# VectorE's order in a decoder layer's software pipeline: x1's sum and the rotation ahead of the statistics of x2 and x1

## The chip, the cores and the metric

The kernel runs on one core of one Trainium2 chip. The metric is the device time of one execution in microseconds (us). The engines are TensorE (PE, its weight loads PEld), VectorE (DVE), ScalarE (ACT), GpSimd (POOL) and SyncE (SP, which only issues transfers here). Each engine works through its own instructions in the order in which they are written; the engines meet only at semaphores.

## What is computed

A decoder layer over 128 sequences of 64 tokens, width 128, 16 heads of 8, all in fp32. In short, with `ln` a layer norm without gains:

```
x1 = x  + self_attention(ln(x))          # rotated queries and keys, causal softmax
y  = ln(x1) + cross_attention(ln(x1))    # linear scores, no softmax: values . keys first
x2 = x1 + ln(y) * gain + bias
x3 = x2 + expert(ln(x2))                 # one of 8 experts per token, the one of largest affinity
```

The third line's norm has its own gain and bias. The affinities of a token to the 8 experts are worked out from the same products as y; the expert's block (128 to 512 to 128 with a relu) runs on rows that were sorted by expert.

## The kernel before, in words

The 8192 tokens are cut into 32 groups of 256 tokens (two tiles of 128 rows each). A software pipeline runs rounds: in each round an engine does one step of several groups at once, and `stage(g, back, op)` means "do `op` for the group that is `back` rounds behind this engine's newest". VectorE's list in `one(g)` has 27 such stages, GpSimd's 12. The order within a round is written out by hand in each engine's `one(g)`, and an engine that waits holds up all that stands behind it. Behind the 36 rounds of VectorE come the 71 expert blocks, which are started while the last four groups drain; there the order is written out apart from `one(g)`, in `second_residual` and the lines around it.

The steps that this text speaks of, by their lines in the profile, in a round's order:

- VectorE: `weighted_turned` and `inverse` (L1416, L1423: the attention's sums turned, and one over the softmax's sums, `rd`), `row_max` twice (L1395), `turned_back` (L1429), `x2_sum` (L1478), `scaled_scores` (L1491, tile `tm`), `max_by_head` (L1406, tile `shift`), `affinities` (L1500, `af`), `stats_x2` (`stat_R`), `x1_sum` (L1439, tile `x`), `stats_x1` (`stat_T`, result `mv_T`), `rotate` (L1375, four instructions into `t1_`, `t2_`, printed `t__0`, `t__1`), `largest` (L1508, `best`), `y_sum` (L1466). All statistics are made by a helper whose lines are L1259 (two) and L1262 (two).
- GpSimd: `divide` (L1878), `std_y` (L1909, L1910, L1913; the last is called pow2 here, tile `sc`), `max_low` (L1870, the maxima's low half), `std_x` (L1851, L1853), `scatter_rows` (L1958, two transfers), `std_x1` (L1889 to L1894; needs `mv_T`, gives `mr`), `std_x2` (L1926 to L1930), `gain` (L1918), `rotated` (L1863, the rotation's second half, `qk`), `offset_x1` (L1901) and three small ones.
- ScalarE: `norm_x1` (L1082, needs `mr`), `squares` (L1109), `values` (L1031, `vau`), `x_turned` (L1021).
- TensorE: `max_rows` (L709, needs GpSimd's `max_low`; VectorE's `max_by_head` needs it), `projected` (L778, x1's sum needs it), `weighted` (L747). `weighted` writes the PSUM bank from which the rotation reads the queries and keys, so it waits for the rotation's last instruction: in the table of banks its line is `"weighted": [(dv_f, "k2", 2), ...]`.

VectorE's `x2_sum` begins with waits for GpSimd, the third of which is for pow2 of its own group:

```
wait(dv, po_t, g.n, "x1b")
wait(dv, po_t, g.n, "zg")
wait(dv, po_t, g.n, "pow2")
```

and GpSimd's `std_x1` with the wait `wait(po, dv_t, g.n, "a1")`, for the second instruction of L1262 on x1. GpSimd's list stands one round behind VectorE's: a group's `std_y` is in GpSimd's round i and its `x2_sum` in VectorE's round i + 1, and so is `stats_x1` in VectorE's round i + 1 ahead of `std_x1` in GpSimd's round i.

Of the kernel before, what the change touches and what calls it, by code (L numbers as in the profile page):

```python
# [144 lines left out]
def decoder_kernel(nc, x, ctx, mask, wself, wcross, bcol, brow, cent, w1t, lngb, b1c, w2t, b2r,  # L145
# [17 lines left out]
    with es:  # L163
# [251 lines left out]
        def stage(g, back, op, *args):  # L415

            if g.back(back).within(NG):
                op(g.back(back), *args)
# [834 lines left out]
        def _(dv):  # L1253
# [348 lines left out]
            def one(g):  # L1602
                stage(g, 5, weighted_turned)
                stage(g, 5, inverse)
                stage(g, 4, row_max, 0)
                stage(g, 4, row_max, 1)
                stage(g, 8, place)
                stage(g, 8, own_rank)
                stage(g, 5, turned_back)
                stage(g, 8, slots)  # L1610
                stage(g, 8, counted)
                stage(g, 8, slot_numbers)
                stage(g, 8, alpha)
                stage(g, 7, x2_sum)
                stage(g, 7, scaled_scores)
                stage(g, 4, max_by_head)
                stage(g, 7, affinities)
                stage(g, 7, stats_x2)
                stage(g, 5, x1_sum)
                stage(g, 5, stats_x1)  # L1620
                stage(g, 2, rotate)
                stage(g, 7, largest)
                stage(g, 6, y_sum)
                stage(g, 7, largest_at)
                stage(g, 2, partners)
                stage(g, 7, first_of_them)
                stage(g, 7, choose)
                stage(g, 0, stats_x)
                stage(g, 4, own_head)
# [49 lines left out]
            def setup(i):  # L1679
# [21 lines left out]
                v.tensor_scalar(pen[:, :], pen[:, :], 0.0, 1.0, ALU.mult, ALU.add).then_inc(s_mask, 1)  # L1701

            rounds(one, NG + 4, early=setup)


# [397 lines left out]
```

## Time and profile before

| what | value |
| --- | --- |
| median of 3 runs | 604.79 us (603.96 to 604.82) |
| the profiled execution's own time | 599.73 us |
| its span, first to last instruction | 597.9 us |
| busy share of the span | PE 90%, DVE 85%, ACT 76%, POOL 71% |
| mean granted TensorE clock | 0.992 of full speed |

The profiled execution is 5.06 us shorter than the median of the other runs, and its span 1.83 us shorter than its own time. Busy shares are means over the whole span; the pipeline's rounds fill it up to about 431 us, the expert blocks the rest.

### The profile page before, as it was taken

The numbers are of one execution on the slowest core, as the hardware profiler recorded it, in microseconds if no ns is written. First come the engines' busy times: TensorE is split into PE (matmuls) and PEld (weight loads), VectorE is DVE, ScalarE is ACT, GpSimd is POOL, SyncE is SP. The second block draws the span as 40 slices with busy tenths as digits, with TensorE's granted clock in tenths as the row PEclk, the third lists the DMA queues.
The fourth block names the chain that finished last, engine by engine and source line by source line (L and its number), as shares of the span: only waits on it lengthen the run. The fifth ranks groups of instructions, "written<-read, shape, count | busy, mean of one in ns | idle before, by whom it ended". The sixth has DMA issues, their size and how long they took to land.

```text
span 597.9 us, 24881 instructions
## 1 busy us (share of the span) xinstructions
PE 538.0 (90%) x7949; PEld 413.5 (69%) x7949; DVE 510.7 (85%) x1794; ACT 457.0 (76%) x1230; POOL 425.3 (71%) x820
## 2 busy tenths in 40 slices
PE   3798899999999999999999988998879999999994
PEld 2456566666666666666666655665668889999994
DVE  2987889989999999999899999999878778777773
ACT  2866677888777887778887776776578878999993
POOL 3333488888888888888888877877767774554543
PEclk9899999999999999999999999999999999999998
DMA  5421111122321122211121111100211223222220
GB/s 173 60 78 29 29 39 39 55 58 73 87 62 56 57 61 77 84 56 56 56 73 57 39 39 38 39 30 21 77 35 52 65 76 94 79 67 70 68 55 9
DMA packets 55182, 35.35 MB, mean 59 GB/s; under 512 B 14976, under 2 KB 50433, under 8 KB 55056
## 3 DMA queue, kind: packets, MB, share of 16 engines
q1 hardware_dynamic: 50160, 24.44, 15.7%
q0 software_dynamic: 4320, 8.66, 4.4%
q8 instruction: 68, 1.11, 0.8%
q10 hardware_dynamic: 576, 0.66, 0.4%
q14 instruction: 58, 0.48, 0.3%
HBM read 24.46 MB, written 9.74 MB: 57 GB/s over the span
## 4 chain that ended last, share of the span: by engine, by line
PE 58%; DVE 19%; issue 12%; ACT 4%; POOL 2%; SPq 1%; DVEq 1%; DMA 1%; ACTq 0%; POOLq 0%
PE side L944 9%; PE side L747 5%; PE side L808 4%; PE quad L927 4%; PE side L927 4%; PE quad L695 4%; PE side L844 4%; PE side L666 3%; PE side L676 3%; DVE t__1 L1375 2%; PE quad L687 2%; DVE t__0 L1375 2%; PE quad L728 2%; DVE stat_T L1259 2%; DVE x L1439 2%
## 5 line engine op out<-in xcount | busy, mean ns | idle before, releaser
L1990 POOL DMA_INDIRECT out<-yo,rb x71 | 69.9, 984 | 58.1 <-DVE yo L1758 52.4
L1042 ACT ACTIVATE ex<-qk,cf 128x512 f32<-128x512 f32 x128 | 81.9, 714 | 0.0
L944 PE MATMUL side<-w,hT 128*128 x568 | 76.7, 278 | 4.7 <-DVE yb L1753 3.4
L1958 POOL DMA_INDIRECT expert_rows<-pay,sli x64 | 65.3, 1020 | 19.5 <-issue 15.6
L1395 DVE TENSOR_REDUCE mx<-quad 128x16 f32<-128x1024 f32 x64 | 74.5, 1206 | 3.1 <-PE quad L695 1.9
L944 PEld LDWEIGHTS side<-w,hT 128*128 128x128 f32 x568 | 69.0, 192 | 7.0 <-issue 6.6
L1058 ACT ACTIVATE prob<-quad 128x1024 f32<-128x1024 f32 x64 | 62.0, 1021 | 7.4 <-PE quad L733 5.6
L747 PE MATMUL side<-prob,vau 128*32 128x64 f32 x2048 | 41.4, 222 | 12.9 <-issue 6.6
L747 PEld LDWEIGHTS side<-prob,vau 128*32 128x32 f32 x2048 | 32.2, 109 | 19.9 <-issue 14.9
L1155 ACT COPY w1b<-w 128x512 f32 x71 | 43.5, 615 | 0.2 <-issue 0.2
L1538 DVE TENSOR_SCALAR xh<-rb 128x128 f32<-128x128 f32 x71 | 25.2, 356 | 20.1 <-issue 19.6
L1074 ACT COPY kv<-side 128x512 f32<-128x512 f32 x32 | 18.7, 585 | 29.8 <-PE side L808 29.8
L1021 ACT COPY xT<-side 128x256 f32<-128x256 f32 x32 | 11.9, 372 | 38.7 <-PE side L657 38.7
L927 PE MATMUL quad<-xhT,w1b 128*128 128x128 f32 x288 | 38.3, 276 | 0.0
L927 PE MATMUL side<-xhT,w1b 128*128 128x128 f32 x280 | 37.2, 276 | 0.0
L666 PE MATMUL side<-xT,ws 128*128 128x256 f32 x128 | 36.0, 405 | 1.1 <-issue 0.7
L1082 ACT ACTIVATE xn<-x,mr,rs_T 128x128 f32<-128x128 f32 x64 | 28.1, 486 | 11.4 <-POOL mr L1894 10.7
L728 PE MATMUL quad<-ex,qk 32*64 32x256 f32 x1024 | 35.8, 387 | 0.9 <-DVE vau L1302 0.9
L695 PE MATMUL quad<-ex,qk 32*64 32x256 f32 x1024 | 36.1, 389 | 0.0
L1031 ACT COPY vau<-side 64x256 f32<-64x256 f32 x64 | 23.4, 366 | 16.2 <-PE side L747 13.8
L927 PEld LDWEIGHTS quad<-xhT,w1b 128*128 128x128 f32 x288 | 35.3, 193 | 0.1
L1133 ACT ACTIVATE xhT<-quad,gb 128x128 f32<-128x128 f32 x71 | 32.9, 465 | 2.8 <-PE quad L910 2.7
(241 smaller groups left out, 1651.1 us busy)
## 6 DMA issues: line engine op xcount, KB each, us to landing
rb<-expert_rows SPq DMA_DIRECT2D x71, 68.0 KB, 1.8
xin<-in_x SPq DMA_DIRECT2D x32, 128.0 KB, 2.5
cin<-in_ctx SPq DMA_DIRECT2D x32, 128.0 KB, 3.3
xr<-in_x SPq DMA_DIRECT2D x32, 128.0 KB, 2.2
w<-in_w1t SPq DMA_DIRECT2D x8, 256.0 KB, 3.6
w<-in_w2t SPq DMA_DIRECT2D x8, 256.0 KB, 3.5
out<-yo,rb POOLq DMA_INDIRECT x71
expert_rows<-pay,sli POOLq DMA_INDIRECT x64, 2.7
```

The costliest lines, as they stand in the source:

```text
L666: last = mm(BANK["queries_keys"][:, i * TG:(i + 1) * TG], w, xT[g.par][:, :], start=True, stop=True)
L695: last = mm(quad[64 * b:64 * b + 64, r_, 256 * j:256 * j + 256], qk[g.par][strip, 0, own], ex[g.par][strip, :, 1, own], start=False, stop= ...
L728: mm(quad[64 * b:64 * b + 64, r_, 256 * j:256 * j + 256], qk[g.par][strip, 1, own], ex[g.par][strip, :, 0, own], start=j == 0, stop=False, ...
L747: last = mm(to[32 * i:32 * i + 32, j, :, r_, :], vau[g.par][:, j, 4 * r_ + i, :], prob[g.par][:, r_, (4 * j + i) * SQ:(4 * j + i + 1) * SQ ...
L927: last = mm(HT[u][c // 2][:, (c % 2) * P:(c % 2 + 1) * P], w1b[u][:, c * P:(c + 1) * P], xhT[u][:, :], start=True, stop=True)
L944: last = mm(YB(b)[:, 0:D], hT[u][:, c, :], w2[:, bass.ds(e, 1), c, :], start=c == 0, stop=c == FC - 1)
L1042: act(ex[g.par][:, i, :, :].rearrange("p a t -> p (a t)"), qk[g.par][:, :, :].rearrange("p a t -> p (a t)"), ACT.Copy, scale=own4[:, i:i + ...
L1058: act(prob[g.par][:, 2 * h_:2 * h_ + 2, :], quad[:, 2 * h_:2 * h_ + 2, :], ACT.Exp).then_inc(*ac_a.done(f"e{h_}"))
L1155: cp(w1b[u][:, :], w1[:, bass.ds(e, 1), :].rearrange("p e f -> p (e f)")).then_inc(*ffn["act_w1"].done("act_w1"))
L1395: v.tensor_reduce(mx[g.par][:, 2 * h_:2 * h_ + 2, :], quad[:, 2 * h_:2 * h_ + 2, :].rearrange("p r (h k) -> p r h k", k=SQ), AX.X, ALU.max ...
L1958: v.indirect_dma_start(out=rows, out_offset=bass.IndirectOffsetOnAxis(ap=sli[g.par][:, j:j + 1], axis=0), in_=pay[g.par][:, j, :], in_offs ...
L1990: v.indirect_dma_start(out=o_rows, out_offset=bass.IndirectOffsetOnAxis(ap=number, axis=0), in_=yo[b.c % 4][:, :], in_offset=None, bounds_ ...
```

## The change

In VectorE's list `x1_sum` and `rotate` now stand directly behind `affinities`, and `stats_x2` and `stats_x1` behind them. Nothing else is touched: no instruction is added or taken away, the waits in each step are the same, and the lists of the other engines and the drain are as they were.

```
                 stage(g, 7, affinities)
+                stage(g, 5, x1_sum)
+                stage(g, 2, rotate)
                 stage(g, 7, stats_x2)
-                stage(g, 5, x1_sum)
                 stage(g, 5, stats_x1)
-                stage(g, 2, rotate)
                 stage(g, 7, largest)
```

On VectorE, in a round in which all these stages have a group (VectorE's rounds 7 to 33, 27 of them), the piece of the order between the maxima's product `shift` and `best`; `stat_R` is x2's, `stat_T` x1's:

```order
 L1406 TENSOR_TENSOR shift<-side,own_i 64x512
 L1500 TENSOR_REDUCE af<-tm 128x16
-L1259 BN_STATS stat_R<-pay 128x6 x2
-L1262 BN_AGGR pay<-stat_R 128x2 x2
 L1439 TENSOR_TENSOR x_1<-side,xr 128x256
+L1375 SCALAR_TENSOR_TENSOR t__0<-side,bc,cf 128x256 x4
+L1259 BN_STATS stat_R<-pay 128x6 x2
+L1262 BN_AGGR pay<-stat_R 128x2 x2
 L1259 BN_STATS stat_T<-x_1 128x6 x2
 L1262 BN_AGGR mv_T<-stat_T 128x2 x2
-L1375 SCALAR_TENSOR_TENSOR t__0<-side,bc,cf 128x256 x4
 L1508 TENSOR_REDUCE best<-af 128x2
```

The rotation's four instructions move up past both statistics, x1's sum past x2's statistics, and `mv_T` now comes behind the rotation.

On GpSimd nothing moves. These are its rows from pow2 (L1913) of one round to the second instruction behind x1's statistics, the same in both kernels (in brackets the semaphores that a row waits for: `dve_cross_b0` is the piece of x1's statistics, `act_front_hi` the maxima's high half):

```order
L1913 TENSOR_TENSOR sc<-ve_U,half 128x2 [waits pool_cross_eps2]
L1870 TENSOR_TENSOR mt<-mx,mt 128x2x16 [waits act_front_hi,pe_scores_for_max_m]
L1851 TENSOR_SCALAR ve_L<-mv_L 128x2 [waits dve_norm_x_b0,act_norm_x_n]
L1853 TENSOR_TENSOR rs_L<-ve_L,half 128x2 [waits pool_norm_x_eps]
L1958 DMA expert_rows<-pay,sli 66688x136 [waits dve_route_al,dve_route_si,act_route_neg,pool_route_R]
L1958 DMA expert_rows<-pay,sli 66688x136
L1889 TENSOR_SCALAR ve_T<-mv_T 128x2 [waits dve_cross_y1,dve_cross_b0,act_cross_n,pool_cross_eps2]
L1890 TENSOR_SCALAR ng<-mv_T 128x2
```

GpSimd meets x1's statistics at the same place of its own list as before, behind the two scattered transfers; what stands behind that row there (the rest of `std_x1`, then `std_x2`, `gain`, `rotated`, `offset_x1`, three small ones, `divide`, `std_y`) is what leads to the next round's pow2.

## Rows read from the trace of the kernel before

**Rows 1.** The page: busy time, share of the span and instructions of each engine.
```profile
PE 538.0 (90%) x7949; PEld 413.5 (69%) x7949; DVE 510.7 (85%) x1794; ACT 457.0 (76%) x1230; POOL 425.3 (71%) x820
```

**Rows 2.** VectorE in order of time, one round (start, us, line, tile).
```profile
207.75 0.61 DVE L1478 SCALAR_TENSOR_TENSOR pay<-yg,sc,x 128x128 f32<-128x128 f32 x2
...
209.03 0.69 DVE L1406 TENSOR_TENSOR shift<-side,own_i 64x512 bf16<-64x512 f32 x1 [0.55 <-PE side L709]
...
209.88 0.48 DVE L1259 BATCH_NORM_STATS2 stat_R<-pay 128x6 f32<-128x128 f32 x2
...
210.60 0.42 DVE L1439 TENSOR_TENSOR x<-side,xr 128x256 f32<-128x256 f32 x1
...
211.46 0.30 DVE L1262 BATCH_NORM_AGGREGATE mv_T<-stat_T 128x2 f32<-128x6 f32 x2
211.68 1.64 DVE L1375 SCALAR_TENSOR_TENSOR t__0<-side,bc,cf 128x256 f32<-128x256 f32 x4
213.24 0.16 DVE L1508 TENSOR_REDUCE best<-af 128x2 f32<-128x16 f32 x1
```

**Rows 3.** TensorE in order of time, the same round.
```profile
208.68 0.23 PE L709 MATMUL side<-ident_b,mt 128*32 128x64 bf16 x4
...
208.97 0.61 PE L778 MATMUL side<-wop,ont 128*128 128x128 f32 x4
...
213.46 0.65 PE L747 MATMUL side<-prob,vau 128*32 128x64 f32 x32 [0.44 <-DVE t__0 L1375]
```

**Rows 4.** GpSimd in order of time, from pow2 of that round to pow2 of the next.
```profile
206.73 0.71 POOL L1913 TENSOR_TENSOR sc<-ve_U,half 128x2 f32<-128x2 f32 x1
...
211.95 0.22 POOL L1889 TENSOR_SCALAR ve_T<-mv_T 128x2 f32<-128x2 f32 x1 [0.18 <-DVE mv_T L1262]
...
215.81 1.27 POOL L1863 TENSOR_TENSOR qk<-t__0 128x512 f32<-128x512 f32 x1
217.05 0.73 POOL L1901 TENSOR_TENSOR x<-x,br 128x256 f32<-128x256 f32 x1
...
218.19 0.78 POOL L1878 TENSOR_TENSOR on<-ot,rd 128x128 f32<-128x128 f32 x2
...
219.37 0.71 POOL L1913 TENSOR_TENSOR sc<-ve_U,half 128x2 f32<-128x2 f32 x1
```

**Rows 5.** GpSimd in order of time, up to VectorE's round 35, without a rotation.
```profile
420.55 0.23 POOL L1889 TENSOR_SCALAR ve_T<-mv_T 128x2 f32<-128x2 f32 x1 [0.41 <-DVE mv_T L1262]
...
426.71 0.70 POOL L1913 TENSOR_TENSOR sc<-ve_U,half 128x2 f32<-128x2 f32 x1
...
431.30 0.23 POOL L1889 TENSOR_SCALAR ve_T<-mv_T 128x2 f32<-128x2 f32 x1 [0.73 <-DVE mv_T L1262]
```

**Rows 6.** VectorE in order of time, its round 35, behind that pow2.
```profile
427.62 0.61 DVE L1478 SCALAR_TENSOR_TENSOR pay<-yg,sc,x 128x128 f32<-128x128 f32 x2 [0.33 <-POOL sc L1913]
...
428.38 0.69 DVE L1406 TENSOR_TENSOR shift<-side,own_i 64x512 bf16<-64x512 f32 x1
...
430.81 0.30 DVE L1262 BATCH_NORM_AGGREGATE mv_T<-stat_T 128x2 f32<-128x6 f32 x2
```

**Rows 7.** GpSimd in order of time, L1889 in VectorE's rounds 7 and 28 (21 rounds between).
```profile
71.53 0.22 POOL L1889 TENSOR_SCALAR ve_T<-mv_T 128x2 f32<-128x2 f32 x1 [3.27 <-DVE mv_T L1262]
...
338.52 0.22 POOL L1889 TENSOR_SCALAR ve_T<-mv_T 128x2 f32<-128x2 f32 x1 [0.24 <-DVE mv_T L1262]
```

**Rows 8.** VectorE in order of time, x1's statistics in its rounds 30 to 33.
```profile
366.00 0.30 DVE L1262 BATCH_NORM_AGGREGATE mv_T<-stat_T 128x2 f32<-128x6 f32 x2
...
380.01 0.30 DVE L1262 BATCH_NORM_AGGREGATE mv_T<-stat_T 128x2 f32<-128x6 f32 x2
...
393.13 0.30 DVE L1262 BATCH_NORM_AGGREGATE mv_T<-stat_T 128x2 f32<-128x6 f32 x2
...
406.33 0.30 DVE L1262 BATCH_NORM_AGGREGATE mv_T<-stat_T 128x2 f32<-128x6 f32 x2
```

**Rows 9.** ScalarE in order of time, the round of rows 2.
```profile
215.41 0.76 ACT L1031 COPY vau<-side 64x256 f32<-64x256 f32 x2 [0.39 <-PE side L747]
217.41 0.37 ACT L1021 COPY xT<-side 128x256 f32<-128x256 f32 x1 [1.24 <-PE side L657]
```

**Rows 10.** Stretches: length, busy us (instructions) of the engines, PE's granted clock, DMA.
```profile
19.00:20.00 1.00, 1.00 (x7) 1.00 (x6) 1.00 (x4) 1.00 (x3) 0.29 (x1) 0.50 0.00 0
...
55.00:71.00 16.00, 13.17 (x213) 9.23 (x211) 13.77 (x37) 9.57 (x25) 7.05 (x15) 1.00 0.10 28
...
203.17:215.81 12.64, 12.01 (x212) 8.45 (x210) 11.69 (x43) 10.00 (x28) 11.02 (x24) 1.00 0.24 70
```

**Rows 11.** TensorE's L666: duration min/median/max in ns.
```profile
L666 PE MATMUL side<-xT,ws x128: 379/379/634, 11.8 to 402.3; 128*128 128x256 f32 x128
```

## The prediction

> **What bounds the kernel now.** I began with the page's busy shares [rows 1]: TensorE and VectorE are both near the top, so neither alone is an answer. The change lies in the rounds, so I next read one steady round engine by engine in order of time; it lasts 12.64 us, in which VectorE is busy 11.69, TensorE 12.01 and GpSimd 11.02 [rows 10]. The reader should look for what each engine waits for. VectorE waits once, 0.55 us for TensorE's L709 ahead of `shift` [rows 2]; TensorE's largest wait is 0.44 us for the rotation, ahead of `weighted` [rows 3]. These two make a ring: VectorE goes from `shift` to the rotation's end (209.03 to 213.24), TensorE from `weighted` to the next L709 and back to `shift`. That ring sets the round today.
>
> A second ring passes through GpSimd. Its L1889 waits for x1's statistics (0.18 us) [rows 4]. From there GpSimd works through to pow2 of the next round (211.95 to 219.37 + 0.71 = 220.08, so 8.13 us) [rows 4]; VectorE's `x2_sum` needs that pow2, and x1's statistics stand behind `x2_sum` on VectorE. In steady rounds this ring has slack: pow2 ends at 207.44 [rows 4], `x2_sum` begins 0.31 us later at its own turn, and `shift` has its 0.55 us behind that [rows 2].
>
> VectorE's round 35 shows the second ring without slack. It has no rotation, and there `x2_sum` does wait for pow2, 0.33 us [rows 6]. The links are then exact: GpSimd's L1889 at 420.55, pow2's end at 427.41 [rows 5], `x2_sum` at 427.62 (0.21 behind pow2), `shift` at 428.38 (0.97 behind pow2), the end of x1's statistics at 430.81 + 0.30 = 431.11 [rows 6], the next L1889 at 431.30 [rows 5]. The ring took 431.30 - 420.55 = 10.75 us.
>
> **The change part by part.** It adds and removes no instruction; it moves three steps on VectorE. Their lengths, start to start [rows 2]: x2's statistics 0.72 us (209.88 to 210.60), x1's sum with x1's statistics 1.08 (210.60 to 211.68), the rotation 1.56 (211.68 to 213.24).
>
> *The rotation earlier.* It moves up past x2's statistics (0.72) and x1's statistics (1.08 less the sum's 0.42, about 0.66), so it ends some 1.38 us sooner in the round. TensorE's 0.44 us wait [rows 3] goes, and the first ring is then at most 12.64 - 0.44 = 12.2 us. GpSimd's second half of the rotation, L1863, doesn't come sooner: it stands behind `std_x1` on GpSimd.
>
> *x1's sum earlier.* It moves up past x2's statistics, to about 209.88. It needs TensorE's L778, which ends at 208.97 + 0.61 = 209.58 [rows 3], so it need not wait. Its second input is a load that its queue issues when the sum two rounds earlier is done; this wait moves earlier too. I cost it at nothing, below nothing too: no engine now waits for the sum itself. If the cover of 0.3 us were gone, VectorE would lose what L778 is late.
>
> *x2's statistics later*, by the sum and the rotation, 0.42 + 1.56 = about 2.0 us. GpSimd reads them in `std_x2`, behind `std_x1`, which will itself be late; no cost of its own.
>
> *x1's statistics later*, by the rotation's 1.56 us, and this is the term that counts. GpSimd reaches L1889 and stands. Queued behind it on GpSimd are the rest of `std_x1`, `std_x2`, `gain`, L1863, `offset_x1`, three small ones, `divide` and `std_y` with pow2: the whole 8.13 us that the next `x2_sum` waits for. So the second ring grows by the 1.56 us of the rotation, which is now inside it.
>
> Its length follows from round 35's 10.75 us. That round lacks the rotation on both engines, so I add GpSimd's L1863, 1.24 us start to start (215.81 to 217.05) [rows 4], and the rotation: 10.75 + 1.24 + 1.56 = **13.55 us** a round. Without the 1.56 the ring is 11.99 us, which fits its 0.65 us of slack in a 12.64 us round. Where GpSimd's `max_low` now follows pow2 without a wait, L709 comes with it; in round 35 the same held, so the 0.97 us to `shift` has it already.
>
> What else is late: `mr` for ScalarE, by the same 1.56 us. ScalarE idles 0.39 + 1.24 = 1.63 us before its next copies in this round [rows 9], and the longer round gives it more; I cost it at nothing. Were that cover gone, 1.56 us over 27 rounds would be 42 us. `turned_back` on VectorE will wait for `divide`, whose end lies 218.19 + 0.78 - 211.95 = 7.02 us behind L1889 [rows 4], 1.1 us ahead of pow2; it will be visible as a wait, but between it and `x2_sum` lies less than that, so pow2 still decides.
>
> *How many rounds.* Between VectorE's rounds 7 and 28 there are 21, which took 338.52 - 71.53 = 266.99 us, 12.71 each [rows 7]. At 13.55 they take 284.55: **+17.6 us**. In the next rounds VectorE also makes the expert table and needs about 14 us by itself (366.00 to 380.01) [rows 8]; a ring of 13.55 hides in that, so they cost 0. The last two with a shorter round, 13.12 (380.01 to 393.13) and 13.20 (393.13 to 406.33) [rows 8], grow to 13.55: +0.43 + 0.35 = **+0.8 us**. Behind round 33 the rotation is gone and the lateness of x1's statistics with it; the rounds of the pipeline's start have gaps of several us on GpSimd (3.27 at L1889) [rows 7] and I cost them at 0, between -0.5 and +0.5. The drain and the expert blocks are shifted, not changed.
>
> Sum: 17.6 + 0.8 = 18.4 us on a span of 597.9, that is 616.3, or 618.1 for the profiled execution's 599.73. The runs' median is 604.79, 5.06 us longer than that execution, and I add the same sum to it: 604.8 + 18.4 = **623 us**.
>
> Bounds of the ring: if the links between GpSimd and VectorE are shorter than in round 35 by their whole 0.21 and 0.19 us [rows 5, 6], the round is 13.15 and the sum 21 x 0.44 = 9 us, so 614. If `shift` falls back behind a further wait as long as today's 0.55 [rows 2], it is 14.1, the sum 29 + 2, so 636. I take the value of round 35, as it is the same chain of instructions.
>
> **The rivals.** *Faster: the first ring decides.* TensorE waits 0.44 us a round for the rotation and the change ends that. Over 27 rounds it is 12 us, so 593 us; VectorE's 0.55 us of idle time would allow it. For it: these are the waits that one sees. The Trainium skill's "Perfetto Trace Analysis", section Optimization Strategies, says to speed up the engines that TensorE idles for; by that rule this is the result. The trace agrees with it as far as TensorE's own wait goes. Against it: the second ring must stay under 12.2 us for this, and from the rows it is 13.55. It decides only if x1's statistics could be 1.56 us late against a slack of 0.65, so I give it 5 in 100.
>
> *No change: the gain and the loss meet.* For the time to stay within 0.2% (1.2 us, about what a measurement here can tell from no change) the second ring would have to be 12.7 us, 0.85 less than the rows add up to, more than both its links together. 3 in 100; 605 us. That the change does not do what it says is excluded: the order of the instructions shows it in each of the 27 rounds.
>
> *Slower by more: TensorE's clock.* With more waiting TensorE might be granted the lower level. At 19 to 20 us, behind a thin stretch at the start, the clock was 0.50 (1.2 GHz) [rows 10]; L666 then takes up to 634 ns in place of 379 [rows 11]. Were 4 us of each round's matmuls at that level, they would take 2.7 us longer; TensorE's slack in a round of 13.55 is 1.5, so 1.2 x 27 = 32 us more, 655. Against it: from 55 to 71 us TensorE was busy for 13.17 of 16.00 us, 82%, and kept 1.00 [rows 10]; here it would be 12.0 of 13.55, 89%. 2 in 100. The Trainium skill's "TensorE: Matmul & The Clock Gate", Part 1, says that activity sets the clock between these two levels, which is why I ask; the rows speak against it here.
>
> *Slower by less or somewhat more,* from the bounds: 610 to 617 with 7 in 100, 629 to 640 with 6 in 100.
>
> **How the numbers follow.** The forecast, the second ring at 13.4 to 13.75 us, has 77 in 100: 617 to 629. With the cases around it slower has 77 + 7 + 6 + 2 = 92, faster 5, the same 3. For the range I take in the lower bound of the links and the forecast's own upper end: 613 to 629.
>
> **What would show it.** In the profile after: in rounds 8 to 28 VectorE waits for GpSimd ahead of `turned_back` (about 0.9 us) and of `x2_sum` (about 0.4), both of which have no wait now, and its wait for L709 is gone; GpSimd's wait at L1889 grows from 0.18 to over 1 us; L1889 comes every 13.55 us; TensorE waits for L709's input and no longer for the rotation. The prediction is wrong if `x2_sum` starts without a wait for pow2, or if L1889 comes every 12.2 to 12.7 us.

## The result: slower by 2.45%, through the ring that runs over GpSimd

The changed kernel takes 618.35 us in the median of 9 runs (613.48 to 620.97), the kernel before 603.69 us in the median of the 10 runs beside them (600.96 to 604.82). The ratio is 1.0245 (95% interval 1.0218 to 1.0272), 14.7 us more. The forecast was 623, 18.4 us more, with a range of 613 to 629.

The profiled execution of the changed kernel took 620.63 us, with a span of 618.8. That is 2.3 us over its median, and the profiled execution of before was 4.0 us under its own. So the two traces differ by 20.9 us where the medians differ by 14.7, and what follows reads steady rounds first, since they repeat.

GpSimd in order of time (start in us, duration, line, tile; in brackets the wait just ahead and what ended it), from VectorE's round 7 to its round 28; these rows answer to [rows 4, 7]:

```profile
75.33 0.22 POOL L1889 TENSOR_SCALAR ve_T<-mv_T 128x2 f32<-128x2 f32 x1 [4.84 <-DVE mv_T L1262]
...
217.22 0.71 POOL L1913 TENSOR_TENSOR sc<-ve_U,half 128x2 f32<-128x2 f32 x1
...
223.25 0.22 POOL L1889 TENSOR_SCALAR ve_T<-mv_T 128x2 f32<-128x2 f32 x1 [1.60 <-DVE mv_T L1262]
...
230.66 0.71 POOL L1913 TENSOR_TENSOR sc<-ve_U,half 128x2 f32<-128x2 f32 x1
...
236.70 0.22 POOL L1889 TENSOR_SCALAR ve_T<-mv_T 128x2 f32<-128x2 f32 x1 [1.60 <-DVE mv_T L1262]
...
357.69 0.22 POOL L1889 TENSOR_SCALAR ve_T<-mv_T 128x2 f32<-128x2 f32 x1 [1.60 <-DVE mv_T L1262]
```

The wait at L1889 has gone from 0.18 to 1.60 us, and it stands in every steady round. The round is 236.70 - 223.25 = 13.45 us. The 21 rounds took 357.69 - 75.33 = 282.36 us, 15.4 more than the 266.99 of before. From L1889 to pow2's end GpSimd takes 230.66 + 0.71 - 223.25 = 8.12 us, unchanged; the rest, 5.32 us, is VectorE's part.

VectorE in order of time, the same round, which answers to [rows 2]:

```profile
216.92 0.45 DVE L1429 STREAM_TRANSPOSE ont<-on 128x256 f32<-128x256 f32 x1 [0.82 <-POOL on L1878]
...
218.12 0.62 DVE L1478 SCALAR_TENSOR_TENSOR pay<-yg,sc,x 128x128 f32<-128x128 f32 x2 [0.44 <-POOL sc L1913]
...
218.90 0.69 DVE L1406 TENSOR_TENSOR shift<-side,own_i 64x512 bf16<-64x512 f32 x1
...
219.87 0.42 DVE L1439 TENSOR_TENSOR x<-side,xr 128x256 f32<-128x256 f32 x1
220.21 1.65 DVE L1375 SCALAR_TENSOR_TENSOR t__0<-side,bc,cf 128x256 f32<-128x256 f32 x4
221.78 0.47 DVE L1259 BATCH_NORM_STATS2 stat_R<-pay 128x6 f32<-128x128 f32 x2
...
222.38 0.47 DVE L1259 BATCH_NORM_STATS2 stat_T<-x 128x6 f32<-128x128 f32 x2
222.76 0.30 DVE L1262 BATCH_NORM_AGGREGATE mv_T<-stat_T 128x2 f32<-128x6 f32 x2
222.99 0.17 DVE L1508 TENSOR_REDUCE best<-af 128x2 f32<-128x16 f32 x1
223.22 0.47 DVE L1466 TENSOR_TENSOR y<-side,xn 128x304 f32<-128x304 f32 x1
```

The two waits for GpSimd are those that the prediction named, 0.82 and 0.44 us, and the 0.55 us ahead of `shift` are gone. Read the ring from the wait at L1478: pow2 ends at 217.93, `x2_sum` follows at once, and x1's statistics end at 222.76 + 0.30 = 223.06, with the rotation's 1.57 us between x1's sum and the first statistics.

TensorE in order of time, the same round, against [rows 3]:

```profile
218.24 0.23 PE L709 MATMUL side<-ident_b,mt 128*32 128x64 bf16 x4 [0.29 <-issue]
...
222.52 0.65 PE L747 MATMUL side<-prob,vau 128*32 128x64 f32 x32
223.84 0.68 PE L676 MATMUL side<-ws,xT 128*128 128x128 f32 x4 [0.67 <-DVE y L1466]
```

TensorE no longer waits for the rotation at L747. But it now waits 0.67 us at L676 for y's sum, a wait that no part of the prediction names. L676 (`values`) writes the PSUM bank from which y's sum reads, so its line in the table of banks has `(dv_t, "y1", -4)`. It matters below.

Where the 20.9 us between the two spans lie, by the starts of L1889: 3.80 up to VectorE's round 7 (71.53 to 75.33), 15.37 in the 21 rounds to round 28, -0.49 in the rounds 28 to 33 (68.30 before, 357.69 to 425.50 now), and 2.2 behind them.

### The profile page after: what moved, and what is told of

It reads as the page before. It is cut to its first block, busy times and chain, and to the rows that moved or that the text cites. A ratio compares the mean times of both kernels' runs of the same rounds, so it can differ in the third digit from the quotient of the medians.

```text
span 618.8 us, 24881 instructions
## 1 busy us (share of the span) xinstructions
PE 547.5 (88%) x7949; PEld 417.2 (67%) x7949; DVE 507.4 (82%) x1794; ACT 456.1 (74%) x1230; POOL 420.1 (68%) x820
## 4 chain that ended last, share of the span: by engine, by line
PE 67%; DVE 15%; issue 10%; ACT 3%; SPq 1%; DVEq 1%; POOL 1%; DMA 0%; ACTq 0%; POOLq 0%
PE side L944 8%; PE quad L695 5%; PE side L747 5%; PE side L808 4%; PE quad L927 4%; PE side L927 4%; PE side L844 3%; PE side L666 3%; PE quad L728 3%; PE side L676 3%; PE quad L733 3%; PE quad L687 3%; PE side L778 2%; DVE t__1 L1375 2%; PE side L791 2%
## 5 line engine op out<-in xcount | busy, mean ns | idle before, releaser
L1958 POOL DMA_INDIRECT expert_rows<-pay,sli x64 | 65.4, 1022 | 18.4 <-issue 16.1
L1082 ACT ACTIVATE xn<-x,mr,rs_T 128x128 f32<-128x128 f32 x64 | 28.1, 486 | 58.4 <-POOL mr L1894 58.4
L1889 POOL TENSOR_SCALAR ve_T<-mv_T 128x2 f32<-128x2 f32 x32 | 7.2, 224 | 57.5 <-DVE mv_T L1262 57.5
L747 PE MATMUL side<-prob,vau 128*32 128x64 f32 x2048 | 41.4, 222 | 0.3 <-ACT prob L1058 0.3
L728 PE MATMUL quad<-ex,qk 32*64 32x256 f32 x1024 | 37.4, 401 | 1.4 <-DVE vau L1302 1.4
L666 PE MATMUL side<-xT,ws 128*128 128x256 f32 x128 | 36.1, 406 | 1.0 <-issue 0.7
L676 PE MATMUL side<-ws,xT 128*128 128x128 f32 x128 | 22.3, 298 | 16.4 <-DVE y L1466 8.4
L695 PE MATMUL quad<-ex,qk 32*64 32x256 f32 x1024 | 35.8, 387 | 0.7 <-ACT ex L1042 0.7
L927 PEld LDWEIGHTS side<-xhT,w1b 128*128 128x128 f32 x280 | 35.6, 197 | 0.3
L747 PEld LDWEIGHTS side<-prob,vau 128*32 128x32 f32 x2048 | 31.4, 109 | 6.1 <-ACT prob L1058 0.4
```

Source lines behind the costliest of these rows:

```text
L666: last = mm(BANK["queries_keys"][:, i * TG:(i + 1) * TG], w, xT[g.par][:, :], start=True, stop=True)
L695: last = mm(quad[64 * b:64 * b + 64, r_, 256 * j:256 * j + 256], qk[g.par][strip, 0, own], ex[g.par][strip, :, 1, own], start=False, stop= ...
L728: mm(quad[64 * b:64 * b + 64, r_, 256 * j:256 * j + 256], qk[g.par][strip, 1, own], ex[g.par][strip, :, 0, own], start=j == 0, stop=False, ...
L747: last = mm(to[32 * i:32 * i + 32, j, :, r_, :], vau[g.par][:, j, 4 * r_ + i, :], prob[g.par][:, r_, (4 * j + i) * SQ:(4 * j + i + 1) * SQ ...
L927: last = mm(HT[u][c // 2][:, (c % 2) * P:(c % 2 + 1) * P], w1b[u][:, c * P:(c + 1) * P], xhT[u][:, :], start=True, stop=True)
L1958: v.indirect_dma_start(out=rows, out_offset=bass.IndirectOffsetOnAxis(ap=sli[g.par][:, j:j + 1], axis=0), in_=pay[g.par][:, j, :], in_offs ...
```

## The experiments

Theory: x1's statistics behind the rotation lengthen the ring L1889, pow2, `x2_sum`, x1's statistics, L1889; nothing else in the change costs. Rival 1: the lateness of x2's statistics (or of statistics at all) costs. Rival 2: TensorE's clock. Rival 3: what costs is the lateness of `mr` for ScalarE, which waits 2.10 us for it in the changed kernel (its norm at L1082, 224.86 us), and what TensorE makes of ScalarE's copies.

All kernels below compute everything. The measured column of rounds is from the starts of L1889 in each trace: "steady" the round around 210 to 260 us, "28 to 33" the five rounds in which VectorE also makes the expert table.

| kernel | steady round | rounds 28 to 33 | median us | ratio to before (95%) |
| --- | --- | --- | --- | --- |
| before | 12.64 | 68.30 | 603 to 604 | 1 |
| changed | 13.44 | 67.81 | 618.35 | 1.0245 (1.0218 to 1.0272) |
| e1 x1's statistics first | 12.65 | 68.77 | 602.0 | 0.9977 (0.9956 to 0.9998) |
| e2 the two statistics exchanged | 12.82 | 67.97 | 605.59 | 1.0042 (1.0027 to 1.0057) |
| e3 changed, L1901 ahead | 12.77 | 64.08 | 599.76 | 0.9952 (0.9928 to 0.9976) |
| e4 before, L1901 ahead | 12.64 | 66.66 | 600.47 | 0.9965 (0.9946 to 0.9983) |
| e6 before, table moved | 12.64 | 67.99 | 600.32 | 0.9964 (0.9947 to 0.9981) |
| e7 only x1's statistics late | 13.43 | 67.78 | 618.19 | 1.0251 (1.0216 to 1.0287) |
| e8 e1, y's sum ahead | 12.35 | 71.94 | 599.82 | 0.9934 (0.9911 to 0.9957) |
| e9 e8, L1901 ahead | 12.24 | 68.28 | 594.89 | 0.9864 (0.9834 to 0.9895) |
| e11 e9, table moved | 12.24 | 63.24 | 588.11 | 0.9757 (0.9717 to 0.9797) |
| e12 x1's statistics behind y | 14.06 | 71.47 | 643.61 | 1.0668 (1.0626 to 1.071) |

### e7 and e2: which statistics

e7, against the changed kernel: only x1's statistics stand behind the rotation.

```
                 stage(g, 7, affinities)
+                stage(g, 7, stats_x2)
                 stage(g, 5, x1_sum)
                 stage(g, 2, rotate)
-                stage(g, 7, stats_x2)
                 stage(g, 5, stats_x1)
```

> Order on VectorE: x2's statistics directly behind the affinities as in the kernel before, then x1's sum, the rotation, and x1's statistics behind it. Theory: only x1's statistics count, and they come as late as in the changed kernel (the same four steps lie ahead of them), so the ring is 13.45 us a round and the ratio 1.021 to 1.027. Rival 1 (x2's statistics, or the lateness of x1's sum's place): x2's statistics are where they were before, so the ratio is 1.00 or below.

e2, against the changed kernel: the two statistics exchanged.

```
                 stage(g, 2, rotate)
-                stage(g, 7, stats_x2)
                 stage(g, 5, stats_x1)
+                stage(g, 7, stats_x2)
```

> Order on VectorE: x1's sum, rotation, x1's statistics, x2's statistics: the changed kernel with its two statistics exchanged. Theory: x1's statistics end 0.60 us sooner than in the changed kernel (stat_R at 221.78 to stat_T at 222.38), so the ring through GpSimd is 13.45 - 0.60 = 12.85 us, L1889 comes every 12.85 us, and the ratio to before is 1.00 to 1.007. Rival 1 (x2's statistics cost): they are 0.58 us later than in the changed kernel, so the ratio is 1.0245 or more.

e7 is the changed kernel over again (13.43 us, 1.0251) though x2's statistics stand where they always stood. e2 makes them later still and is 12.8 us quicker than the changed kernel. Rival 1 falls in both, and each round is within 0.03 us of what the theory gave. GpSimd's group L1889 of e7, from 100 to 330 us (count | busy, mean ns | idle ahead and its cause):

```profile
L1889 POOL TENSOR_SCALAR ve_T<-mv_T 128x2 f32<-128x2 f32 x18 | 4.0, 223 | 29.0 <-DVE mv_T L1262 29.0
```

The same group of e2:

```profile
L1889 POOL TENSOR_SCALAR ve_T<-mv_T 128x2 f32<-128x2 f32 x18 | 4.0, 224 | 18.0 <-DVE mv_T L1262 18.0
```

29.0 / 18 = 1.61 us a round against 1.00: 0.61 us less, and the round is 0.61 us shorter.

### e3 and e4: the same ring, shortened on GpSimd

Both move one 0.73 us instruction in GpSimd's list to a place ahead of x1's statistics; e3 in the changed kernel, e4 in the kernel before.

```
                 stage(g, 7, scatter_rows)
+                stage(g, 5, offset_x1)
                 stage(g, 4, std_x1)
 ...
-                stage(g, 5, offset_x1)
```

> The changed kernel, and on GpSimd the step that adds the bias to x1 (L1901, 0.73 us) moved from behind the rotation's second half to a place directly ahead of x1's statistics, into the 1.60 us in which GpSimd waits at L1889. Theory: what lies between L1889 and pow2 is shorter by 0.69 us (228.32 to 229.01), the ring is 13.45 - 0.69 = 12.76 us, GpSimd's wait at L1889 falls to about 0.2 to 0.9 us, and the ratio to before is 0.998 to 1.004, 14 us under the changed kernel. Rival 3 (the lateness goes by way of ScalarE: mr, the norm of x1 at L1082, and what TensorE makes of it): mr comes no sooner behind the statistics than in the changed kernel, so the round stays at 13.45 and the ratio at about 1.0245.

> The kernel before, VectorE's order untouched, with GpSimd's L1901 (0.73 us) moved ahead of x1's statistics as in e3. A control. Theory: before the change the ring of VectorE and TensorE sets the round at 12.64 us and the ring through GpSimd has slack, so 0.69 us less in the latter gives nothing in the steady rounds: L1889 still every 12.6 to 12.7 us, ratio 0.995 to 1.002 (the rounds in which VectorE makes the table may shift by some us either way). Rival (GpSimd's list is the bound in both kernels, and e3 gained because any work taken out of its way gains): 0.69 us a round here too, ratio about 0.97.

GpSimd's group L1889 of e3, from 100 to 330 us:

```profile
L1889 POOL TENSOR_SCALAR ve_T<-mv_T 128x2 f32<-128x2 f32 x18 | 4.0, 223 | 16.1 <-DVE mv_T L1262 16.1
```

The same group of e4:

```profile
L1889 POOL TENSOR_SCALAR ve_T<-mv_T 128x2 f32<-128x2 f32 x18 | 4.5, 248 | 0.0
```

In the changed kernel the round falls from 13.44 to 12.77 us, 0.67 of the 0.69 us that were taken out of the ring, and GpSimd still waits there, 16.1 / 18 = 0.89 us a round. In the kernel before the wait is gone altogether and the round stays at 12.64. So the ring through GpSimd binds after the change and not before it. Rival 3 falls with it. ScalarE waits for `mr` in both kernels; first the changed one:

```profile
224.86 0.88 ACT L1082 ACTIVATE xn<-x,mr,rs_T 128x128 f32<-128x128 f32 x2 [2.10 <-POOL mr L1894]
```

And e3:

```profile
217.18 0.88 ACT L1082 ACTIVATE xn<-x,mr,rs_T 128x128 f32<-128x128 f32 x2 [1.78 <-POOL mr L1894]
```

ScalarE gets `mr` no sooner behind x1's statistics, still waits 1.78 us for it, and the round is 0.67 us shorter. e3's ratio, 0.9952, lies below the 0.998 to 1.004 that were expected. Both kernels come out under the kernel before, e3 by 0.5% though its steady round is longer; in the traces this lies in the rounds 28 to 33 (64.08 and 66.66 us against 68.30); see e6.

### e12: a larger dose

Against the changed kernel:

```
-                stage(g, 5, stats_x1)
                 stage(g, 7, largest)
                 stage(g, 6, y_sum)
+                stage(g, 5, stats_x1)
```

> The changed kernel with x1's statistics moved still further back, behind best and y's sum. Theory: every us by which x1's statistics are later lengthens the ring through GpSimd by that us; they move back by best and y's sum, 0.62 us (222.99 to 223.61 in the changed kernel's round), so L1889 comes every 13.45 + 0.62 = 14.07 us, GpSimd's wait there grows from 1.60 to about 2.2 us, and over some 23 rounds the time grows by 14 us more: ratio to before 1.044 to 1.053. Rival (the round of 13.45 us is set elsewhere, by what the rotation or x2's statistics hold up): x1's statistics have room, y's sum comes 0.6 us sooner for TensorE's L676, and the ratio stays at 1.0245 or falls.

The round is 14.06 us and GpSimd's wait 35.8 / 16 = 2.24 us:

```profile
L1889 POOL TENSOR_SCALAR ve_T<-mv_T 128x2 f32<-128x2 f32 x16 | 3.6, 224 | 35.8 <-DVE mv_T L1262 35.8
```

The round is as expected, the total is not: 643.6 us where about 633 were expected. Against the trace of the changed kernel, 13.1 us lie in the 21 rounds, 3.5 ahead of round 7, 3.7 in the rounds 28 to 33 and 4.4 behind. The expectation counted some 23 rounds, but the 21 and the five from 28 to 33 are 26, which at 0.62 us make 16.1 of these two parts' 16.8 us. At the start y's sum waits for TensorE's L862 in two rounds, 1.48 us ahead of 58.31 and 0.75 us ahead of 77.53, and x1's statistics now stand behind it: 2.2 of the 3.5 us. Why the end pays 4.4 us more stays open.

### e1: x1's statistics first, and the ring that was thought shorter

Against the changed kernel:

```
                 stage(g, 5, x1_sum)
+                stage(g, 5, stats_x1)
                 stage(g, 2, rotate)
                 stage(g, 7, stats_x2)
-                stage(g, 5, stats_x1)
```

> Order on VectorE behind the affinities: x1's sum, x1's statistics, rotation, x2's statistics. Theory (ring through GpSimd): x1's statistics no longer stand behind the rotation, so L1889 waits only for what it did before; the link that remains is x2's statistics to L1926, which stands 1.58 us behind L1889 (223.25 to 224.83 in the changed kernel's round), so the ring is 13.45 - 1.58 = about 11.9 us and no longer decides. What decides is then the ring of rotation and L709 at 12.05 to 12.2 us a round: over some 25 rounds 0.5 to 0.65 us less than before each, a ratio to before of 0.974 to 0.982, about 590 to 593 us. Rival 1 (it is x2's statistics, or any statistics behind the rotation, that cost): x2's statistics are even later here than in the changed kernel, so the ratio stays at 1.02 or above. Rival 2 (TensorE's clock): no statement on the order, the ratio goes with the granted clock.

One stage moved, and the loss is gone (0.9977), with x2's statistics later than in the changed kernel. That, too, speaks against rival 1. But the round is 12.65 us and not 12.05 to 12.2, so half of the expectation failed. Two rows of TensorE in a round of e1, in order of time, show why:

```profile
215.47 0.65 PE L747 MATMUL side<-prob,vau 128*32 128x64 f32 x32
216.62 0.68 PE L676 MATMUL side<-ws,xT 128*128 128x128 f32 x4 [0.49 <-DVE y L1466]
```

And VectorE in the same round of e1:

```profile
211.54 0.69 DVE L1406 TENSOR_TENSOR shift<-side,own_i 64x512 bf16<-64x512 f32 x1 [0.53 <-PE side L709]
...
215.99 0.47 DVE L1466 TENSOR_TENSOR y<-side,xn 128x304 f32<-128x304 f32 x1
```

The wait for the rotation is gone and a wait for y's sum stands in its place. The ring of VectorE and TensorE has two ways back to TensorE. One leads from the rotation to L747, the other from y's sum to L676. Reordering the four stages ahead of y's sum brings y's sum no nearer. In the kernel before, y's sum on VectorE, in the round of [rows 2], was:

```profile
213.31 0.46 DVE L1466 TENSOR_TENSOR y<-side,xn 128x304 f32<-128x304 f32 x1
```

And L676 on TensorE, also of before:

```profile
214.05 0.71 PE L676 MATMUL side<-ws,xT 128*128 128x128 f32 x4
```

There L676 began 0.28 us behind y's end at 213.77. In e1, where it does wait, it begins 216.62 - 216.46 = 0.16 us behind. So the second way had only 0.12 us of slack. And y's sum did not come sooner in e1's order: it starts 4.45 us behind `shift` (211.54 to 215.99), where before it was 4.28 (209.03 [rows 2] to 213.31). These 0.17 us use up the 0.12, and the round stays at 12.65.

### e8 and e9: y's sum ahead

e8, against e1:

```
                 stage(g, 2, rotate)
+                stage(g, 6, y_sum)
                 stage(g, 7, stats_x2)
                 stage(g, 7, largest)
-                stage(g, 6, y_sum)
```

> e1's order with y's sum (L1466) moved up from behind x2's statistics and best to directly behind the rotation. In e1 the round stayed at 12.65 us, and TensorE's wait stood no longer at L747 for the rotation but at L676 for y's sum, 0.49 us. Theory (the ring of VectorE and TensorE has two ways, by the rotation to L747 and by y's sum to L676, and the second was 0.05 us shorter at most): with y's sum 0.85 us sooner the wait at L676 goes and that ring falls to 12.65 - 0.49 = 12.16 us; x2's statistics, now 0.47 us later, make the ring through GpSimd at L1926 11.9 + 0.5 = 12.35 us, which then decides: a round of 12.2 to 12.4 us, ratio 0.983 to 0.992. Rival (e1 stood at 12.65 because TensorE's or VectorE's own work can't go faster): the round stays at 12.6 us, ratio 0.995 or above.

e9 is e8 with GpSimd's list as in e3.

> e8 with GpSimd's L1901 moved ahead of x1's statistics. Theory: the ring through x2's statistics loses 0.69 us and is 11.7 us, so the ring of VectorE and TensorE decides at about 12.16 us a round; ratio 0.975 to 0.985, under e8. Rival (own work of TensorE or VectorE bounds): as e8, no further gain.

e8's round is 12.35 us and e9's 12.24, against 12.35 and 12.16 expected. Their ratios, 0.9934 and 0.9864, lie just above what was expected; in the traces the rounds with the table gained nothing in e9 (68.28 us) and lost in e8 (71.94). GpSimd's group L1926 (it waits for x2's statistics) of e8, from 100 to 330 us, shows the ring that limits e8:

```profile
L1926 POOL TENSOR_SCALAR ve<-pay 128x2 f32<-128x2 f32 x19 | 4.2, 223 | 10.9 <-DVE pay L1262 10.9
```

The same group of e9, which is nearly free of it:

```profile
L1926 POOL TENSOR_SCALAR ve<-pay 128x2 f32<-128x2 f32 x19 | 4.2, 223 | 3.1 <-DVE pay L1262 2.2
```

10.9 / 19 is 0.57 us a round, 3.1 / 19 is 0.16. In e9's round TensorE is busy almost throughout (length, then busy us of PE, PEld, DVE, ACT, POOL, the granted clock, DMA share and GB/s):

```profile
209.95:222.20 12.25, 12.06 (x213) 8.37 (x211) 11.75 (x43) 9.89 (x28) 10.93 (x25) 1.00 0.23 66
```

12.06 of 12.25 us: only 0.19 us of idle time are left on TensorE, so VectorE's order has little more to give. That TensorE's own work is now the bound is read from this share and not shown, as no run takes work from TensorE. The rule of the Trainium skill's "Perfetto Trace Analysis", Optimization Strategies, on which the prediction's faster rival drew, is seen at work in e8 and e9. With both of TensorE's waits gone, for the rotation and for y's sum, the ratio is 0.9934 in e8, and 0.9864 in e9, where GpSimd's ring is shorter too. With only the one wait gone that the trace of before shows, it is 0.9977 in e1.

### e6 and e11: the rounds with the expert table

The parts of the table run at the end of VectorE's rounds 28 to 33, as GpSimd does L1863. In the trace of before they last far longer than in the trace of the changed kernel. First VectorE in order of time, before the change:

```profile
356.38 1.29 DVE L1645 CAST full<-te 128x8 f32<-128x8 int32 x1
...
370.36 0.21 DVE L1652 TENSOR_REDUCE cum<-below 128x8 f32<-128x64 f32 x1
370.60 1.30 DVE L1654 TENSOR_TENSOR geb<-cf,cum 128x256 f32<-128x256 f32 x1
```

GpSimd at the same times, before the change:

```profile
356.38 1.27 POOL L1863 TENSOR_TENSOR qk<-t__1 128x512 f32<-128x512 f32 x1
...
370.35 1.27 POOL L1863 TENSOR_TENSOR qk<-t__0 128x512 f32<-128x512 f32 x1
371.58 0.90 POOL L1901 TENSOR_TENSOR x<-x,br 128x256 f32<-128x256 f32 x1
```

The same two instructions of VectorE in the changed kernel:

```profile
373.61 0.16 DVE L1645 CAST full<-te 128x8 f32<-128x8 int32 x1
...
387.28 0.42 DVE L1654 TENSOR_TENSOR geb<-cf,cum 128x256 f32<-128x256 f32 x1
```

And L1863 on GpSimd in the changed kernel:

```profile
374.97 1.28 POOL L1863 TENSOR_TENSOR qk<-t__1 128x512 f32<-128x512 f32 x1
...
388.42 1.27 POOL L1863 TENSOR_TENSOR qk<-t__0 128x512 f32<-128x512 f32 x1
```

A conversion of 8 numbers a row lasts 1.29 us when it starts with GpSimd's L1863, and 0.16 us when L1863 comes later. The reduction at 370.36 runs beside the same L1863 and keeps its 0.21 us (0.21 too in the changed kernel, at 387.04). Rows of e9 show both cases side by side; first VectorE:

```profile
350.27 0.17 DVE L1645 CAST full<-te 128x8 f32<-128x8 int32 x1
350.48 1.25 DVE L1647 TENSOR_TENSOR below<-upto,full 128x64 f32<-128x64 f32 x1
```

Then GpSimd:

```profile
350.37 1.27 POOL L1863 TENSOR_TENSOR qk<-t__1 128x512 f32<-128x512 f32 x1
```

The cast starts 0.10 us ahead of L1863 and lasts 0.17 us; the product behind it starts 0.11 us after L1863 and lasts 1.25, where the changed kernel has 0.22 (at 373.80). The Trainium skill's "SBUF — State Buffer", section Who interferes with whom, says that VectorE and GpSimd share one pair of ports as an exclusive lock, that VectorE's casts and its instructions with two inputs from SBUF can be caught in it, and that its reductions on trn2 are not; these rows agree.

e6, against the kernel before (the call from the end of a round goes, and a part runs one round later behind the affinities, while GpSimd issues its transfers):

```
                 stage(g, 7, affinities)
+                if EARLY_AT < g.n <= EARLY_AT + PARTS:
+                    early_table(g.n - 1 - EARLY_AT)
 ...
-                if EARLY_AT <= i < EARLY_AT + PARTS:
-                    early_table(i - EARLY_AT)
```

> The kernel before, with VectorE's parts of the expert table moved from the end of a round, where they run beside GpSimd's L1863, to a place behind the affinities of the next round, where GpSimd issues its two scattered transfers. Theory (such an instruction waits as long as GpSimd's own is at work, which is why the table's rounds take 14.0 us): L1645, L1654, L1656 and L1669 take 0.15 to 0.45 us here instead of 0.69 to 1.30, the table's rounds take 12.65 us plus the parts' own 0.3 to 1.2 us, and the time falls by 1 to 4 us, ratio 0.993 to 0.999. Rival (the table's rounds are long because VectorE simply has more to do in them, or for the table's own chain of waits): the instructions keep their lengths, the rounds stay near 14.0 us, ratio 1.000.

e11 is e9 with the same move.

> e9 with the parts of the expert table moved as in e6. Theory: in e9's table rounds (13.81, 13.76, 13.94 us) L1647, L1654, L1667 and L1669 lasted 0.73 to 1.40 us beside GpSimd's L1863; behind the affinities, beside the transfers' issue, they take 0.15 to 0.45, and these rounds take 12.25 us plus the parts' own 0.3 to 1.2: 2 to 4 us less than e9, ratio 0.978 to 0.985. Rival (in e6 the gain was of another kind, or e9's TensorE-bound rounds can't use it): as e9, 0.986.

The table's cast and its comparison in e6, VectorE in order of time (the added lines shift the numbers by two: L1647 is L1645 of before, L1656 is L1654):

```profile
364.35 0.16 DVE L1647 CAST full<-te 128x8 f32<-128x8 int32 x1
...
377.77 0.42 DVE L1656 TENSOR_TENSOR geb<-cf,cum 128x256 f32<-128x256 f32 x1
```

So the length of these instructions is settled: it goes with what GpSimd does beside them. What this is worth is less plain. In e6 the first three of the rounds fell from 42.28 to 40.01 us, but the next two grew from 26.02 to 27.98, and the stretch as a whole is 67.99 against 68.30. The new place has a price, which the trace of e6 shows. In VectorE's round 32 the part's three instructions (0.98 us from 390.96) stand ahead of the rotation, which ends at 395.39, and TensorE waits for it at L747:

```profile
395.59 0.61 PE L747 MATMUL side<-prob,vau 128*32 128x64 f32 x29 [1.49 <-issue]
```

The profile names no engine for these 1.49 us, but L747 starts 0.20 us behind the rotation's end. TensorE's granted clock in that round is 0.88, where before had 1.00 (columns as above):

```profile
394.02:408.55 14.53, 12.76 (x201) 8.78 (x194) 11.57 (x43) 8.75 (x26) 9.91 (x21) 0.88 0.11 31
```

The timed runs show 0.9964 all the same. In e11 the same stretch falls from e9's 68.28 to 63.24 us, and the ratio from 0.9864 to 0.9757, beyond what was expected. e11 is the best version: 588.11 us, faster than both kernels.

## Why the prediction was right, and where its steps were off

*The second ring decides.* Shown: e7, e2, e3 and e12 move x1's statistics or the work between L1889 and pow2, and the round follows within 0.03 us each time; e1 takes the ring away and the loss goes.

*The ring's length, 13.55 us.* Measured 13.45. GpSimd's part was as read from the rows. VectorE's part, from pow2's end to L1889, came out at 5.32 us in place of 5.45. The steps as far as `shift` kept their 0.97 us. From x1's sum to its statistics' end the rows of before have 210.60 to 211.76, 1.16 us [rows 2]; here it is 3.19 us with 1.57 of rotation and 0.60 of x2's statistics within it, so 1.02 remain, 0.14 less. (x2's statistics are 0.12 us shorter than their 0.72 of before too, but x1's sum starts as much later behind `shift`.) The sum's own statistics no longer start right behind the sum whose output they read, but behind other work; that this is why they are shorter is likely and not shown. Over 21 rounds the term of 17.6 us was 15.4: the term was mis-sized.

*The rounds with the table, +0.8 us.* Measured -0.5. The step took it that VectorE "needs about 14 us by itself" there. Part of the 14 us was instructions held up beside GpSimd's L1863, and the later GpSimd freed them: the first three of these rounds took 357.69 to 398.32, 40.63 us, against 42.28 before.

*The start, 0 within 0.5 us.* Measured 3.80 us up to round 7 in this pair of traces. The first L1889 is late by 43.28 - 40.64 = 2.64 us; 1.56 of this would be the rotation ahead of x1's statistics, which the prediction did not count for the rounds that fill the pipeline. The rest comes from ahead of the first moved instruction; the granted clock from 28 to 40 us was 0.86 here and 1.00 before, so this part need not be the change. e6 has the order of before up to round 28, and its L1889 of round 7 starts at 73.39 us, 1.86 later than in this trace of before. So some half of the 3.80 us arises without the change.

*The drain shifted and unchanged.* In this pair 2.2 us longer, with TensorE's granted clock at 0.55 and 0.50 of full speed in two stretches, the second behind 2.56 us of idle time, where before had 1.00 from 430 to 480 us. The two stretches of the changed kernel (columns as above):

```profile
434.00:437.50 3.50, 3.50 (x43) 1.89 (x44) 3.22 (x15) 1.22 (x3) 2.19 (x3) 0.55 0.14 43
455.00:460.00 5.00, 4.53 (x21) 4.38 (x22) 2.04 (x10) 1.95 (x9) 3.11 (x7) 0.50 0.05 15
```

So the rival of TensorE's clock may have at most these 2.2 us and a part of the start's 3.80, and nothing of the 21 rounds, where the granted clock is 1.00:

```profile
75.33:357.69 282.36, 257.65 (x4459) 178.12 (x4455) 248.75 (x886) 208.98 (x568) 226.83 (x484) 1.00 0.20 57
```

*`mr` late costs nothing.* ScalarE does wait for it, 2.10 us a round; in e3 it still waits 1.78 us, and the round falls by 0.67.

*The first ring falls to at most 12.2 us.* This step failed, without harm to the forecast. The prediction followed one way of that ring, by the rotation, and overlooked the other by y's sum. e1 showed 12.65 us in its place, and the rival "the first ring decides" would have ended at about 602 us, not 593. e8 and e9 move y's sum and get the gain.

*What would show it.* The signs named were there: 0.82 and 0.44 us on VectorE, 1.60 at L1889, no wait for L709 on VectorE, and 0.29 us ahead of L709 on TensorE. The profile names no engine for the last, but L709 (218.24) starts 0.09 us behind the end of GpSimd's L1870 (217.90 + 0.25). TensorE's 0.67 us at L676 was not among them.

*The sum.* In the medians the forecast of 623 us was 4.65 too long, and three differences of one sign make up 4.6 of it: 2.2 from the 21 rounds, 1.3 from the rounds with the table, and 1.1 because the kernel before has 603.69 us in ten runs where the three that the prediction had gave 604.79. By this sum the start and the drain, which differ by 6.0 us in the two traces, cost about nothing in the medians, as forecast; no run shows this by itself.

What stays open: how much of the other half of the 3.80 us at the start belongs to the change, and e12's 4.4 us at the end.

## What to carry to other kernels

When an order is changed to end one engine's wait, follow every ring that passes the moved instructions, also one that shows almost no wait: here L1889 waited only 0.18 us, the ring had 0.76 us of slack by the result (1.56 less the 0.80 by which the round grew; 0.65 by the prediction), and the change put 1.56 us into it. Look at what the waiting engine needs next, too, since behind the wait for the rotation stood a way through y's sum with only 0.12 us of slack. A round's own length is no constant: where instructions last several times their usual time, see what the other engine does beside them before you call it the engine's own need.

## What the runs showed of the hardware

VectorE's small instructions of 0.16 to 0.42 us (L1645, L1654) lasted 1.29 and 1.30 us when they started with GpSimd's L1863 of 1.27 us or 0.25 us behind its start, and 0.17 us (L1645 in e9) when the start was 0.10 us ahead. It goes the other way as well: GpSimd's L1870, the maxima's low half, has a mean of 358 ns in the steady rounds of before, and of 247 ns in the changed kernel, where it starts ahead of VectorE's `x2_sum`. Within before it lasts 0.39 to 0.41 us in the 13 rounds in which it starts just behind the start of `x2_sum`, and 0.24 in the five in which it starts ahead of it. The group of before, from 100 to 330 us:

```profile
L1870 POOL TENSOR_TENSOR mt<-mx,mt 128x32 bf16<-128x32 f32 x18 | 6.4, 358 | 7.3 <-ACT mt L1052 7.3
```

And that of the changed kernel:

```profile
L1870 POOL TENSOR_TENSOR mt<-mx,mt 128x32 bf16<-128x32 f32 x17 | 4.2, 247 | 0.0
```
